# An attention and mixture-of-experts kernel: planned engine orders with new costs and due times, fills and output weights issued later, final gathers issued mid-run

## Chip, core and metric

The kernel runs on one core of one Trainium2 chip. The metric is the device time of one execution in microseconds (us). A core has five engines that run their own instruction streams and meet only at semaphores: TensorE (PE; its weight loads are PEld), VectorE (DVE), ScalarE (ACT), GpSimd (POOL) and SyncE (SP), which here issues DMAs only.

## What is computed

One layer over x with 2048 tokens of 256 features in fp32. Both branches read the same layer-normed x:

```python
def _L0_attn_ref(x, w_qkv, w_o, q_norm_w, q_norm_b, k_norm_w, k_norm_b):
    qkv = x @ w_qkv.T
    qg, k, v = jnp.split(qkv, [2 * H * D, 2 * H * D + KV * D], axis=-1)
    q, gate = jnp.split(qg, 2, axis=-1)
    ...
    q = _layernorm(q, q_norm_w, q_norm_b)
    k = _layernorm(k, k_norm_w, k_norm_b)
    ...
    q = _rope(q, cos, sin)
    k = _rope(k, cos, sin)
    ...
    scores = jnp.einsum('bhqd,bhkd->bhqk', q, k) / math.sqrt(D)
    causal = jnp.tril(jnp.ones((S, S), bool))
    scores = jnp.where(causal[None, None], scores, -jnp.inf)
    attn = jax.nn.softmax(scores, axis=-1)
    out = jnp.einsum('bhqk,bhkd->bhqd', attn, v)
    ...
    out = out * jax.nn.sigmoid(gate)
    return out @ w_o.T

def _L0_ffn_ref(x, w_router, w_fc, w_proj):
    ...
    top_vals, top_idx = jax.lax.top_k(router_logits, TOP_K)
    probs = jax.nn.softmax(top_vals, axis=-1)
    ...
    h = jnp.einsum('nc,ecd->ned', x_flat, w_fc)
    h = jnp.square(jax.nn.relu(h))
    y = jnp.einsum('ned,edc->nec', h, w_proj)
    out = jnp.einsum('nec,ne->nc', y, w_tok)
    ...
xn = _layernorm(x, axis=-1)
x = x + _L0_attn_ref(xn, ...) + _L0_ffn_ref(xn, ...)
```

There are 16 heads over 4 key and value heads of D = 128, and 8 experts of which each token takes two.

## The kernel before

Every product is made of three fp32r matmuls, hi x hi, hi x lo and lo x hi: the operands are split by a ScalarE copy (the high part) and a VectorE subtraction (the low part). Attention runs over four groups g of four heads and, in each, over 16 tiles t of 128 queries. A tile has: projections Q, KV and G; copies out of PSUM (q_take, kv_take); the norm and rotation, shared between VectorE (sumsq, same, rope_b) and GpSimd (tables, swap, rstd); transposes QT and KT with their splits (q_hi, q_lo, k_hi, k_lo); scores in chunks of 512 keys, row maxima (max, lines 1099 to 1107), exp (line 843); for two heads at a time the transposes of probs (turn_probs, line 1263), their split p_hi (line 862) and p_lo (line 1114), and the product with v (pv); then the gate (tanh, inv, gate_scale, GT, og) and the output product OUT, added into acc (out_add, line 1140). acc holds x first and the result at the end.

The experts run on 23 slots of 256 tokens. Routing is computed on VectorE (route_a, route_b, route_c, 31 small steps) from logits transposed by TensorE (L, LT, RANK). Twelve fills copy rows of x into the slot buffer xs in memory (line 602), 32 scatters on GpSimd (line 735) put the normed rows at their slots, xs_load, fc_load and pj_load bring a slot's rows and weights, and y_store writes its result to yb. At the end 32 gathers on GpSimd (line 742) bring each token's two rows back, and comb (line 1167) adds them into acc, weighted: two VectorE instructions a tile.

What runs when is laid down before the kernel is built. `program_steps` lists all steps with their queue, a cost in us, the steps they need and a due time; `plan_program` deals them out: again and again it takes, of all queues' first steps, the one that can start earliest, and among those that can start at once the one that is due first. The result is one fixed order for each engine. Due times of attention come from `due_times`, which walks through groups, tiles and head pairs from DUE["start"]; those of experts from DUE["moe"] in steps of 43.84. They rank steps and make nothing wait on the chip, where only semaphores count.

SBUF is shared by hand: gathered_rows (32 KB a partition) lies over xT_hi and xT_lo; normed x (xn_rows) over the second half of the keys' and values' buffers and others, so kv_take of tile 8 waits for all scatters; the routing's scratch and the constants lie in probs[:, 1, 0], and three of the four logit copies in gate and oT. Wo is loaded into the buffer of the first half of the weights, w_raw; the second half of group 0's weights has its own place (w_raw_1).

## Time and profile before

| | us |
|---|---|
| median of 3 runs | 1650.5 (1647.97 to 1650.75) |
| the profiled execution, whole | 1652.97 |
| its span, first to last instruction | 1650.9 |
| TensorE busy | 1558.7 (94%) |
| VectorE busy | 1318.0 (80%) |
| ScalarE busy | 1154.2 (70%) |
| GpSimd busy | 525.5 (32%) |

Busy times are those of one profiled execution. Ends of matmuls are modelled, so that TensorE's busy share is an upper one. The granted clock of TensorE is given as a share of 2.4 GHz; its other level is 1.2 GHz. Bracketed numbers in rows of a timeline are the idle time of that engine before the instruction and what ended it.

### The profile page before, as it was taken

How to read it: one execution, taken by the hardware profiler on the slowest of the kernel's cores; microseconds unless marked ns; L12 is line 12 of the kernel's file. 1: busy time of each engine (PE TensorE's matmuls, PEld its weight loads, DVE VectorE, ACT ScalarE, POOL GpSimd, SP SyncE). 2: the span in 40 equal slices, each digit the busy share in tenths (PEclk: the TensorE clock that was granted, in tenths of full speed). 3: DMA queues.
4: the chain of work that ended last, by engine and by line, in shares of the span. 5: the costliest groups of instructions: out<-in, count | busy, mean ns of one | idle time of the engine just before them, and what ended most of it. 6: DMA issues, size and time to landing. Idle time of an engine off the chain costs nothing.

```text
span 1650.9 us, 30205 instructions
## 1 busy us (share of the span) xinstructions
PE 1558.7 (94%) x10845; PEld 1387.8 (84%) x10845; DVE 1318.0 (80%) x2872; ACT 1154.2 (70%) x3007; POOL 525.5 (32%) x725
## 2 busy tenths in 40 slices
PE   2699999999999999999999999999999999999987
PEld 1488888888888898888898889888888898888976
DVE  3898778777789888778679988777778988877757
ACT  1477677677777777767677777776777777776654
POOL 2588222211064323121016432221104633312124
PEclk9899999999999999999999999999999999999999
DMA  7012110000110000000011000010011100000014
GB/s 257 20 50 68 43 30 28 11 22 28 42 60 24 12 30 7 25 28 28 22 55 43 18 24 11 28 30 15 16 42 42 32 6 11 5 3 1 1 33 122
DMA packets 46646, 56.67 MB, mean 34 GB/s; under 512 B 4576, under 2 KB 43232, under 8 KB 46304
## 3 DMA queue, kind: packets, MB, share of 16 engines
q1 hardware_dynamic: 43424, 46.34, 9.1%
q0 software_dynamic: 3072, 8.39, 1.6%
q8 instruction: 86, 1.41, 0.4%
q14 instruction: 64, 0.52, 0.1%
HBM read 42.40 MB, written 18.35 MB: 37 GB/s over the span
## 4 chain that ended last, share of the span: by engine, by line
PE 56%; DVE 17%; ACT 12%; POOL 6%; issue 4%; DMA 3%; SPq 1%; POOLq 0%; ACTq 0%; DVEq 0%
PE bank L1183 31%; PE o_bank L1183 13%; PE pt_bank L1263 9%; ACT probs L843 5%; DVE neg_chunk_max L1102 4%; DVE pT_lo L1114 4%; ACT pT_hi L862 3%; POOL gathered_rows L742 2%; DVE t_same L1074 1%; POOL xs L735 1%; DMA w_raw<-in_w_o 1%; ACT gate L853 1%; PE bank L1284 1%; POOL t_swap L721 1%; DVE t_same L1070 1%
## 5 line engine op out<-in xcount | busy, mean ns | idle before, releaser
L1114 DVE TENSOR_TENSOR pT_lo<-pt_bank,pT_hi 128x512 fp32r<-128x512 f32 (+1 forms) x576 | 372.5, 656 | 159.2 <-ACT pT_hi L862 155.6
L843 ACT ACTIVATE probs<-bank,neg_max 128x512 f32<-128x512 f32 (+3 forms) x640 | 397.6, 631 | 123.7 <-DVE neg_max L1107 110.3
L862 ACT ACTIVATE pT_hi<-pt_bank 128x512 fp32r<-128x512 f32 (+1 forms) x576 | 329.9, 581 | 142.4 <-PE o_bank L1183 94.6
L1102 DVE TENSOR_REDUCE neg_chunk_max<-bank 128x1 f32<-128x512 f32 (+3 forms) x576 | 341.1, 617 | 49.3 <-PE bank L1183 42.0
L721 POOL TENSOR_TENSOR t_swap<-qk_raw,table_swap 128x256 f32<-128x256 f32 (+1 forms) x256 | 136.7, 565 | 715.1 <-ACT t_same L807 714.1
L1183 PE MATMUL o_bank<-pT_hi,v_hi 128*128 128x256 f32 x1088 | 340.8, 313 | 5.3 <-ACT oT L874 4.9
L1263 PE MATMUL pt_bank<-ident_f,probs 128*128 128x128 f32 x2176 | 324.2, 275 | 20.4 <-DVE pT_lo L1114 19.1
L1183 PE MATMUL o_bank<-pT_hi,v_lo 128*128 128x256 f32 x1088 | 307.6, 283 | 0.0
L1183 PE MATMUL o_bank<-pT_lo,v_hi 128*128 128x256 f32 x1088 | 307.0, 282 | 0.0
L1263 PEld LDWEIGHTS pt_bank<-ident_f,probs 128*128 128x128 f32 x2176 | 249.8, 141 | 50.1 <-DVE pT_lo L1114 30.5
L1183 PE MATMUL bank<-kT_hi,qT_hi 128*128 128x512 f32 (+3 forms) x640 | 252.5, 395 | 5.2 <-ACT probs L843 3.7
L1183 PE MATMUL bank<-kT_lo,qT_hi 128*128 128x512 f32 (+3 forms) x640 | 233.8, 365 | 0.0
L1183 PE MATMUL bank<-kT_hi,qT_lo 128*128 128x512 f32 (+3 forms) x640 | 233.6, 365 | 0.0
L1183 PEld LDWEIGHTS o_bank<-pT_hi,v_hi 128*128 128x128 f32 x1088 | 208.0, 191 | 10.2 <-ACT oT L874 5.3
L1183 PEld LDWEIGHTS o_bank<-pT_lo,v_hi 128*128 128x128 f32 x1088 | 207.9, 191 | 1.4
L1183 PEld LDWEIGHTS o_bank<-pT_hi,v_lo 128*128 128x128 f32 x1088 | 206.4, 190 | 0.0
L1183 PE MATMUL bank<-w_hi,xT_hi 128*128 128x512 f32 (+1 forms) x384 | 146.0, 380 | 10.6 <-DVE oT L1131 4.2
L1183 PEld LDWEIGHTS bank<-kT_hi,qT_hi 128*128 128x128 f32 x640 | 122.3, 191 | 28.2 <-ACT probs L843 13.2
L705 POOL TENSOR_TENSOR table_same<-ln_w,angles 128x256 f32<-128x256 f32 x64 | 49.7, 776 | 282.1 <-DVE t_same L1074 282.0
L1183 PE MATMUL bank<-w_lo,xT_hi 128*128 128x512 f32 (+1 forms) x384 | 138.8, 362 | 0.0
L1183 PE MATMUL bank<-w_hi,xT_lo 128*128 128x512 f32 (+1 forms) x384 | 138.5, 361 | 0.0
L1183 PEld LDWEIGHTS bank<-kT_hi,qT_lo 128*128 128x128 f32 x640 | 120.7, 189 | 19.0
(168 smaller groups left out, 3024.2 us busy)
## 6 DMA issues: line engine op xcount, KB each, us to landing
rows<-xs SPq DMA_DIRECT2D x23, 256.0 KB, 2.7
expert_raw<-in_w_fc SPq DMA_DIRECT2D x23, 256.0 KB, 3.0
expert_raw<-in_w_proj SPq DMA_DIRECT2D x23, 256.0 KB, 2.7
yb<-rows SPq DMA_DIRECT2D x23, 256.0 KB, 2.1
xs<-in_x SPq DMA_DIRECT2D x11, 512.0 KB, 9.9
w_raw<-in_w_in SPq DMA_DIRECT2D x7, 640.0 KB, 3.9
angles<-in_cos_sin SPq DMA_DIRECT2D x64, 64.0 KB, 1.8
acc<-in_x SPq DMA_DIRECT2D x4, 512.0 KB, 9.3
```

Of the source, the lines that this page charges most:

```text
L705: pool.tensor_tensor(halves(table_same[:]), halves(ln_w[:]), cos_t, ALU.mult)
L721: ins = pool.tensor_tensor(t_swap[:, heads, to], qk_raw[:, heads, of], table_swap[:, i:i + 1, to].to_broadcast([P, count, 64]), ALU.mult)
L735: pool.indirect_dma_start(xs, bass.IndirectOffsetOnAxis(place[:, j, t:t + 1], 0), xn[t], None)\
L742: pool.indirect_dma_start(gathered_rows[:, j, t, :], None, yb, bass.IndirectOffsetOnAxis(place[:, j, t:t + 1], 0))\
L843: act.activation(probs[:, u, h % 2, c * CHUNK:c * CHUNK + width], bank("scores", g, t, h, c)[:, 0:width], ACT.Exp, bias=neg_max[:, u, h % ...
L853: ins = act.activation(gh, gh, ACT.Identity, bias=inv, scale=inv)
L862: act.activation(pT_hi[:, n % PT_RING, 0:width], pt_bank[n % 2][:, 0:width], ACT.Copy)\
L1070: dve.tensor_tensor(t_same[:], t_same[:], t_swap[:], ALU.add).then_inc(both_done, 1)
L1102: dve.tensor_reduce(neg_chunk_max[:, u, h % 2, c:c + 1], scores, AX.X, ALU.max, negate=True)\
L1114: dve.tensor_tensor(pT_lo[:, n % PT_RING, 0:width], pt_bank[n % 2][:, 0:width], pT_hi[:, n % PT_RING, 0:width].bitcast(F32), ALU.subtract) ...
L1183: ins = pe.matmul(out_ap, s, m, start=(start and done == 1), stop=(stop and done == last))
L1263: ins = pe.transpose(pt_bank[n % 2][:, (2 * jj + hh) * P:(2 * jj + hh + 1) * P], probs[:, p, hh, j * P:(j + 1) * P], ident_f[:])
```

## The change

All of it lies in the plan, in what shares memory with what, and in three waits.

- Costs of steps are changed to longer or shorter ones (exp of 512 keys 0.58 to 0.67, tables 3.7 to 4.0, route_a 3.4 to 4.4, scatter and gather 1.1 to 1.27, stats 2.2 to 1.75 and others), and DMAs are modelled as one stream of 330 bytes a nanosecond with 2 us of landing.
- Due times: attention starts at 25.18 (was 45) and takes 0.51 (0.63) a chunk; the experts' stay. So attention's due times end at 1253 (1312), those of the last expert at 1074 (1074).
- SyncE's order at the start: x's first quarter, constants, both halves of the weights, angles, norm weights, then x's other quarters. Wo's split is due 25.13 after the first tile's begin (was 9.5).
- Fill k waits for the rotation tables of tile 1 + k // 3. exp of the second head pair of tile 4 waits for the logits' transposes (was: for all of routing), that of tile 8 for all of routing.
- gathered_rows has 4 tiles in place of 16 and lies over the experts' weights; gathers wait for the last y_store and, from tile 4 on, for the adds of the four tiles before, and no longer for the last projections. Gathers and adds are due from 1118 on, 2.13 apart, the adds 14 later (was 1500).

```diff
-DUE = {"start": 45.0, "per_step": 1.16, "per_chunk": 0.63, "per_tile": 3.1, "scale": 1.0, "qkv": -53.13,
-       "rope": -13.87, "turn": -30.86, "v_lo": -16.14, "gate": 5.0, "inv": 2.8, "turn_gate": 9.45, "og": 6.48,
-       "out": 20.46, "out_add": 12.11, "scores": -12.35, "max": -7.91, "exp": -3.43, "prob_step": 1.94,
-       "pv": 7.88, "p_hi": 2.22, "p_lo": 1.0, "moe": 110.0, "moe_step": 43.84, "moe_evict": -3.9,
-       "route": 29.9, "scatter": 80.39, "next_w": -19.58, "window": 0.02}
+DUE = {"start": 25.18, "per_step": 1.16, "per_chunk": 0.51, "per_tile": 3.1, "scale": 1.0, "qkv": -45.57,
+       "rope": -10.57, "turn": -23.36, "v_lo": -39.5, "gate": 5.04, "inv": 11.03, "turn_gate": 9.45,
+       "og": 6.48, "out": 20.67, "out_add": 12.11, "scores": -12.25, "max": -5.92, "exp": -4.01,
+       "prob_step": 1.94, "pv": 7.88, "p_hi": 2.22, "p_lo": 1.0, "moe": 109.93, "moe_step": 43.84,
+       "moe_evict": -2.71, "route": 29.9, "scatter": 80.39, "next_w": -39.04, "window": 0.02, "wo": 25.13,
+       "scatter_step": 1.35, "comb": 0.0, "comb_step": 2.13}
...
+            add("sp", ("w_load", 0, 1), 0.5, [], 0, 640)
...
-        add("sp fill", ("fill", k), 0.45, [("angle_load", 0, 1)], 12 + 4 * k, 5.0)
+        add("sp fill", ("fill", k), 0.45, [("tables", 0, 1 + k // 3)], 30 + k, 512)
...
-        at = begin[g, 1, 0]
+        at = begin[g, 0, 0] + DUE["wo"]
         add("act wo", ("wo_hi", g), 0.95, [("wo_load", g), ("OUT", g - 1, T - 1) if g else None], at)
...
-                    late = [("route_c",)] if (g, t, p) == (0, 4, 1) else []
-                    add("act S", ("exp", g, t, h, c), 0.15 + w / 1200,
+                    late = [("route_c",)] if (g, t, p) == (0, 8, 1) else [("LT",)] if (g, t, p) == (0, 4, 1) else []
+                    add("act S", ("exp", g, t, h, c), 0.24 + w / 1200,
...
+        at = DUE["moe"] + DUE["moe_step"] * NSLOT + DUE["comb"] + DUE["comb_step"] * t
+        free = ("comb", t - 1) if t >= 4 and t % 4 == 0 else None
         for j in range(2):
-            add("pool ga", ("gather", t, j), 1.1, [("y_store", NSLOT - 1)] + used, 1500 + t, 2.5)
+            add("pool ga", ("gather", t, j), 1.27, [("y_store", NSLOT - 1), free if j == 0 else None], at, 2.0)
...
+        add("dve comb", ("comb", t), 1.05, [("gather", t // 4 * 4 + 3, 1)], at + 14)
...
-                start = 0.0
+                start = due[step] if engine == "sp" else 0.0
...
+        if engine == "sp":
+            transfers = max(transfers, clock[engine]) + lands[step] / BYTES_US
+            done[step] = transfers + LANDING
...
-        with nc.sbuf_tensor("gathered_rows", [P, 2, T, C], F32) as gathered_rows:
...
+        with nc.sbuf_tensor("gathered_rows", [P, 2, 4, C], F32) as gathered_rows:
...
+                    w.wait_ge(tables_done, 2 + a[0] // 3)
...
-                    w.wait_ge(filled, max(fill[product, G - 1, T - 1] for product in ("Q", "KV", "G")))
-                    pool.indirect_dma_start(gathered_rows[:, j, t, :], None, yb,
+                    if t >= 4:
+                        w.wait_ge(acc_done, acc_number["comb", t // 4 * 4 - 1])
+                    pool.indirect_dma_start(gathered_rows[:, j, t % 4, :], None, yb,
```

## Rows read from the trace of the kernel before

**Rows 1.** Table of stretches: from:to, length, busy us by engine, PEclk, DMA share, GB/s

```profile
core 0: us, PE busy (x) PEld busy (x) DVE busy (x) ACT busy (x) POOL busy (x), PEclk, DMA share, GB/s
0.00:10.00 10.00, 0.00 (x0) 0.00 (x0) 1.86 (x9) 1.90 (x5) 0.47 (x7) 1.00 0.59 180
...
0.00:60.00 60.00, 23.91 (x87) 14.82 (x88) 33.13 (x82) 15.04 (x28) 20.75 (x36) 0.94 0.56 188
60.00:100.00 40.00, 29.99 (x196) 24.47 (x196) 33.32 (x95) 21.07 (x66) 26.03 (x34) 0.83 0.09 29
100.00:200.00 100.00, 95.33 (x653) 84.62 (x652) 86.08 (x199) 72.95 (x197) 67.99 (x84) 0.98 0.18 56
200.00:1600.00 1400.00, 1374.13 (x9680) 1233.29 (x9680) 1130.93 (x2432) 1026.08 (x2676) 383.01 (x544) 1.00 0.08 23
450.00:500.00 50.00, 46.57 (x341) 42.18 (x340) 43.33 (x96) 38.27 (x102) 26.35 (x35) 1.00 0.17 52
1595.00:1651.00 56.00, 40.36 (x277) 35.33 (x275) 37.43 (x73) 22.89 (x53) 31.05 (x32) 0.91 0.38 113
1605.00:1615.00 10.00, 5.77 (x25) 5.15 (x26) 6.00 (x13) 0.90 (x2) 7.56 (x9) 0.51 0.37 105
1643.00:1651.00 8.00, 2.79 (x22) 2.35 (x20) 3.19 (x7) 1.01 (x2) 0.00 (x0) 1.00 0.19 61
```

**Rows 2.** Timeline of SyncE and ScalarE, 12 to 42: start, length, instruction

```profile
12.34 10.57 SPq L602 DMA_DIRECT2D xs<-in_x  x12
22.96 0.58 SPq L621 DMA_DIRECT2D w_raw<-in_w_o  x1
...
40.41 1.06 ACT L784 ACTIVATE wo_hi<-w_raw 128x1024 fp32r<-128x1024 f32 x1 [10.86 <-DMA w_raw<-in_w_o]
```

**Rows 3.** Timeline of VectorE and TensorE, 41 to 70: the first two tiles

```profile
41.98 1.29 DVE L961 TENSOR_TENSOR xT_lo<-bank,xT_hi 128x512 fp32r<-128x512 f32 x2 [8.88 <-ACT xT_hi L761]
...
57.78 1.31 DVE L1026 TENSOR_TENSOR w_raw<-w_raw,head_mean 128x640 f32<-128x640 f32 x1
...
55.59 0.63 PE L1235 MATMUL bank<-ident_f,t_same 128*128 128x128 f32 x4 [0.70 <-ACT gate L766]
...
56.69 0.50 PE L1183 MATMUL bank<-w_hi,xT_hi 128*128 128x512 f32 x1 [0.27 <-DVE xT_lo L961]
...
60.57 0.22 PE L1183 MATMUL bank<-kT_hi,qT_hi 128*128 128x128 f32 x1
...
68.40 1.00 PE L1235 MATMUL bank<-ident_f,t_same 128*128 128x128 f32 x4 [0.71 <-DVE t_same L1074]
```

**Rows 4.** Timeline of GpSimd and VectorE, 16 to 31: before the first matmul

```profile
21.42 0.56 POOL L687 TENSOR_SCALAR ln_w<-ln_w 128x128 f32<-128x128 f32 x1 [20.41 <-DMA ln_b<-in_k_b]
...
16.91 0.82 DVE L1022 TENSOR_REDUCE head_sum<-probs 128x5 f32<-128x640 f32 x1 [1.02 <-DMA probs<-in_w_in]
...
26.14 4.36 DVE L955 TENSOR_SCALAR xn_rows<-acc,probs 128x256 f32<-128x256 f32 x8 [7.35 <-POOL probs L683]
```

**Rows 5.** Timelines, a stretch and a group: routing and the scatters

```profile
84.76 1.11 PE L1235 MATMUL bank<-ident_f,t_same 128*128 128x128 f32 x4 [6.65 <-DVE t_same L1074]
...
81.03 1.25 POOL L735 DMA_INDIRECT xs<-xn_rows,place  x1 [2.80 <-DVE place L1001]
...
81.00:161.50 80.50, 74.23 (x498) 65.39 (x499) 72.62 (x177) 59.14 (x166) 69.80 (x82) 0.96 0.16 56
...
L735 POOL DMA_INDIRECT xs<-xn_rows,place x32 | 33.3, 1039 | 10.5 <-issue 6.8 <-DVE place L1001 2.8 <-POOL t_swap L721 0.5
```

**Rows 6.** The tail: timelines, and gathers and adds (ns min/median/max, first to last start)

```profile
1365.27 0.38 SPq L653 DMA_DIRECT2D yb<-rows  x1
...
1607.45 1.00 DVE L1167 SCALAR_TENSOR_TENSOR acc<-gathered_rows,p,acc 128x256 f32<-128x256 f32 x2 [7.29 <-DMA gathered_rows<-yb,place]
...
L742 POOL DMA_INDIRECT gathered_rows<-yb,place x32: 942/946/1160, 1595.7 to 1635.3; - x32
L1167 DVE SCALAR_TENSOR_TENSOR acc<-gathered_rows,p,acc x32: 454/484/486, 1607.4 to 1645.3; 128x256 f32<-128x256 f32 x32
```

**Rows 7.** Who waited for whom: us in total, times, longest

```profile
ACT probs L843 <- DVE neg_max L1107: 110.3, 94, 3.3
```

More of the change, by code:

```diff
@@ L162, in program_steps @@
             if g:
-                add("sp w", ("w_load", g, c), 0.45, [("w_low", g, c - 1) if c else ("wo_lo", g - 1)], at, 3.5)
+                add("sp w", ("w_load", g, c), 0.45, [("w_low", g, c - 1) if c else ("wo_lo", g - 1)], at - 8, 640)
             add("dve w", ("centre", g, c), 2.0, [("w_load", g, c)], at if g else 1.5)
@@ L168, in program_steps @@
         if g:
-            add("sp w", ("wo_load", g), 0.45, [("w_low", g, CT - 1)], begin[g, 0, 0], 3.5)
-        at = begin[g, 1, 0]
+            add("sp w", ("wo_load", g), 0.45, [("w_low", g, CT - 1)], begin[g, 0, 0], 512)
+        else:
+            add("sp", ("wo_load", 0), 0.5, [("w_low", 0, 0)], 0, 512)
+        at = begin[g, 0, 0] + DUE["wo"]
         add("act wo", ("wo_hi", g), 0.95, [("wo_load", g), ("OUT", g - 1, T - 1) if g else None], at)
@@ L178, in program_steps @@
             if n_t >= 2:
-                add("sp angles", ("angle_load", g, t), 0.45, [old(t2, "tables")], b0 + DUE["rope"] - 10, 2.2)
-            add("pool rope", ("tables", g, t), 3.7, [old(t1, "rope_b"), old(t1, "same"), ("angle_load", g, t),
+                add("sp angles", ("angle_load", g, t), 0.45, [old(t2, "tables")], b0 + DUE["rope"] - 15, 64)
+            add("pool rope", ("tables", g, t), 4.0, [old(t1, "rope_b"), old(t1, "same"), ("angle_load", g, t),
                                                      ("ln_tables",)], b0 + DUE["rope"])
@@ L191, in program_steps @@
                 b0 + DUE["rope"])
-            add("dve rope", ("sumsq", g, t), 0.95, [("kv_take", g, t)], b0 + DUE["rope"])
-            add("dve rope", ("same", g, t), 0.85, [("kv_take", g, t), ("tables", g, t), old(t1, "rope_b")],
+            add("dve rope", ("sumsq", g, t), 1.0, [("kv_take", g, t)], b0 + DUE["rope"])
+            add("dve rope", ("same", g, t), 0.93, [("kv_take", g, t), ("tables", g, t), old(t1, "rope_b")],
                 b0 + DUE["rope"])
@@ L839, in _ @@
                     if (g, t, h, c) == (0, 4, 2, 0):
+                        w.wait_ge(filled, fill["LT",])
+                    if (g, t, h, c) == (0, 8, 2, 0):
                         w.wait_ge(routing, routing_total)
```

67 lines of the change are left out of this document (33 added, 34 removed).

## The prediction

> **What bounds the kernel now.** I read one table of stretches first [rows 1], then each weak stretch in its own timeline. By the table TensorE idles 36.1 us of the first 60, 10.0 us from 60 to 100, 4.7 us from 100 to 200, then only 25.9 us in the 1400 us up to 1600, and 15.6 us of the last 56. So there are three kernels here: a head of 200 us with 50.8 us idle, a full middle with 1.9% idle, and a tail. The granted clock adds to both ends (levels 1.2 and 2.4 GHz): 0.83 from 60 to 100 is a third of 40 us at the lower level, 0.51 from 1605 to 1615 is nearly all of it.
>
> **Head, why it idles.** SyncE issues the twelve fills (5.9 MB) from 12.3 to 22.9 us, and the output weights behind them; ScalarE waits 10.86 us for those weights, which land at 40.4 [rows 2]. Behind that wait on ScalarE stand two xT_hi copies and the q, k, v copies, and VectorE idles 8.88 us. The first tile's transposes run at 55.59 and the first scores at 60.57 [rows 3]. Before the fills it is order: the second half of the weights (w_1) is issued behind all of x and lands at 16.9; GpSimd waits 20.41 us for ln_b at the head of its queue, so x_rstd behind it comes late and VectorE idles 7.35 us [rows 4]. Later the routing chain of 31 small VectorE steps stands ahead of tile 2's rotation: TensorE waits 6.65 us at 84.76 [rows 5]. From the first scatter at 81.0 to the last GpSimd is the tight engine: 69.8 us busy in 80.5, of them 33.3 us in 32 scatters, each with some 0.3 us behind it, and 36.5 us in the rotations of five tiles, 7.3 us a tile [rows 5].
>
> **Tail, why it idles.** The last expert's store is out at 1365, yet all 32 gathers start at 1595.7, since their buffer lies over xT and must wait for the last projection [rows 6]. They run to 1636 at 1.28 us apiece, and the 16 weighted adds stand in VectorE's order among the last tile's steps: VectorE waits 7.29 us at 1607.45 with p_lo steps queued behind, TensorE stands, and its clock falls [rows 1, 6].
>
> **The change, part by part.**
> Fills: each group of three now waits for the rotation tables of tiles 1 to 4, so no fill is in flight before the tables of tile 1 exist. The fills' own cost (some 1.5 MB a group; 12.3 to 40.4 moved 5.9 MB beside little else, so 5 to 7 us a group) lies beside attention. Queued behind this wait on SyncE are angle loads (64 KB, a tile ahead of use); wo_load is before it. If an angle load falls behind one group it costs up to 5 us of slack that a tile of 12 us has. The scatters wait for the last fill.
> Loads: w_1 goes ahead of x's last three quarters. Up to and with it there are 512 + 190 + 2 x 640 KB = 2.0 MB; the first 10 us moved 1.8 MB (180 GB/s) [rows 1], so I estimate it at 12 us instead of 16.9. Its centring (0.82 + 0.2 + 0.8 us, begun at 16.91), high and low part (1.15 and 1.4 in the planner) make 4.4 [rows 4], with handovers 5.5: ready at 17.5, I take 18, bounds 15.5 and 21. From there I go by tile 1, whose first projection runs at 56.69 and its transposes at 68.40, 11.7 us later, and by tile 0, which needed 5.0 us from transposes to scores, with 2.5 us of centring another group's weights between: 18 + 11.7 + 2.5 = 32 instead of 60.6 [rows 3].
> That is 28 us, but VectorE had done 33.1 us of work by 60 [rows 1], of which that centring (2.5 us up to 59.1) [rows 3] leaves the head; 30.6 remain, and between 4.8 and 32 it can do about 23 (27 less 4 of unavoidable waits). The 7.6 us over are norms and xT_lo that now lie among the first tiles, where VectorE is 83 to 90% busy [rows 1, 5]. Net 21.
> Routing: its reductions keep their due time while attention's begins 20 us earlier, and its scratch moves from the second to the third and fourth chunk of probs, so only tile 8 (was 4) waits for it. It removes some of the 6.65 us; at worst it comes back ahead of a later tile.
> Second bound of the head, GpSimd: the 80.5 us hold 32 x 1.3 = 41.6 us of scatters with their gaps and 36.5 us of rotations, 97% full [rows 5]. After the change scatters can't begin before tile 4's tables plus a landing, which I put at 72 to 78 (five tables at the pace of 11 to 13 us a tile from 22). Then 41.6 + 3 x 7.3 + half of one more = 67 us, at 97% 69: the last scatter at 141 to 147 instead of 161, 14 to 20 us earlier. Tile 8's copies wait for it. So **head: 20 us**, bounds 12 and 30.
> Output weights' split: due 16 us later against attention; it was the stalled step, and the product that needs it comes 30 us after the first scores. Nothing, and the 10.86 us are in the head's sum.
> Tail: without gathers and adds TensorE's 15.6 us of idle keep the closing chain, the 5.2 us from 1643 on: 10.4 us go, and half of the 5.8 us that ran at the lower clock, 2.9 [rows 1]. Some waits for the p_lo chain stay or return (1 to 2 us). **Tail: 12 us**, bounds 8 and 14. What is late next is the closing chain.
> Mid-run: 16 pairs of adds at 1.00 us [rows 6], 16 us of VectorE, now fall at about tile 11 to 13 of the last group (by the due times, about 1118 + 14 of 1253). VectorE has 269 us idle in the middle [rows 1], 19%. Hidden entirely 0, never hidden 16; at that share of busy time a planner that sees idle time fills it first: I take **3 us lost** (16 x 0.19). 32 gathers, 41 us of GpSimd that is 27% busy there: 0, but a new wait: the first gather of tiles 4, 8, 12 waits for the add of the tile before, with swap and rstd queued behind it on GpSimd; and the adds wait for eight gathers (10 us) with p_lo behind. Bounds 0 and four times the 7.29 us of the tail [rows 6]; I take it inside the 3.
> Next groups' weights: loaded and split later or earlier by 20; the stretch where groups change shows TensorE busy 46.6 of 50 us against 49.1 in the mean of the middle [rows 1], and there are three. Gain 0 to 5; I take 0.
> Orders: all five queues are dealt anew with longer costs for exp (512 wide: 0.58 before, 0.67 now). Visible idle of TensorE in the middle is 25.9 us; better orders can give back 10 of it, worse ones can cost the same again. I take **4 gained**, bounds -15 and +15.
> Sum: 20 + 12 - 3 + 4 = 33 us. The profiled execution took 1652.97 us around a span of 1650.9, the median is 1650.5: 1652.97 - 33 = 1620 for that execution, **1617.5** against the median.
>
> **A rule against it.** In the tail the gathers already run beside these adds: 0.942 us at least, 0.946 median, 1.160 at most [rows 6]. The Trainium skill (SBUF — State Buffer, "SBUF: two separate sides") says that a VectorE instruction with two SBUF inputs and a GpSimd instruction that reads SBUF take a shared port pair in turn, the loser being blocked for the whole instruction. By that rule the adds, mid-run, would hold rotations up for up to their own length; the rows bear out at most 0.2 us of it on a gather.
>
> **Rivals.**
> Head given back (0.14): the first tiles are held by VectorE and GpSimd, not by the loads. For: both over 85% busy from 81 to 161.5 [rows 5]. Against: VectorE was busy 33.1 us of the first 60, GpSimd 20.8 [rows 1]. Head 5, tail 12, adds -3: 1636, range 1630 to 1646.
> Better middle (0.14): the new orders give back 15 to 20 us more, at or below 1603. For: ScalarE waits 110.3 us for row maxima [rows 7]. Against: TensorE idles only 25.9 us there.
> Adds or gathers still late (0.04): if the experts' last store slips to 1500 or later, the tail keeps half of the 12 us and the 3 us lost stay: 1626. Against: 230 us of room [rows 6].
> Blocked port (0.03): each add of 0.48 us [rows 6] holds GpSimd's rotation, 32 x 0.48 = 15.4 us on the path of tiles 11 to 13: 1617.5 + 15.4 = 1633. Against: the median gather of the tail (0.946) is no longer than the shortest (0.942) [rows 6].
> **Slower** (0.09), one mechanism: the row maxima. Their due time moves 2 us later and exp's 0.6 earlier, so the room between them shrinks from 4.5 to 1.9 us. There are 128 head pairs; exp stands on ScalarE ahead of pT_hi, and if each pair costs TensorE 0.26 us (33 / 128) of the 110.3 us in which exp waits now, the gain is gone; at 0.4 us it is 1668. Against: due times only rank what is ready. No net change 0.04.
>
> **How the numbers follow.** The forecast (0.52) spans 1603 to 1630. Range 1596 to 1643: it leaves out half of the better middle (0.07) and no change or slower (0.13). Within 0.2%, about what a measurement of this kernel can tell from no change, 0.04; faster 0.87; slower 0.09.
>
> **What would show it.** Head: no wait of ScalarE for w_raw over 2 us, scores by 35 us, last scatter by 147, idle of TensorE up to 200 under 32 us. Tail: no gather after 1500, clock 1.00 in the last 50 us, idle under 6 us there. Middle: TensorE idle within 10 us of 25.9. Wrong if scores start at 32 and the last scatter is still near 160, or if waits for neg_max grow by tens of us.

## The result, and the profile after

| | before | after |
|---|---|---|
| median of 8 runs each | 1651.04 us (1647.97 to 1653.60) | 1592.03 us (1591.27 to 1592.91) |
| span of the profiled execution | 1650.9 | 1590.8 |
| ratio of the medians | | 0.9643, interval 0.9633 to 0.9654 |

The kernel is 59 us faster. 1617.5 was predicted with a range down to 1596: the sign was right, and the time lies below the range. Where the time went is read as the prediction was made, stretch by stretch. First the kernel after, busy times of its page; the table of stretches follows ([rows 1] are its counterparts).

```profile
PE 1537.8 (97%) x10845; PEld 1383.4 (87%) x10845; DVE 1318.7 (83%) x2872; ACT 1154.7 (73%) x3007; POOL 525.7 (33%) x725
```

```profile
0.00:60.00 60.00, 32.78 (x159) 23.14 (x160) 42.51 (x116) 22.02 (x52) 27.20 (x47) 0.91 0.39 113
60.00:100.00 40.00, 34.18 (x239) 29.20 (x236) 36.88 (x94) 27.46 (x78) 23.03 (x32) 0.96 0.31 108
100.00:200.00 100.00, 98.91 (x697) 89.55 (x695) 85.56 (x201) 76.73 (x207) 66.78 (x81) 1.00 0.20 64
200.00:1550.00 1350.00, 1336.09 (x9496) 1208.60 (x9495) 1131.33 (x2426) 1007.53 (x2626) 408.64 (x567) 1.00 0.10 29
475.00:500.00 25.00, 25.00 (x187) 22.91 (x186) 24.00 (x59) 19.90 (x55) 14.25 (x20) 1.00 0.13 39
1535.00:1591.00 56.00, 50.83 (x360) 45.65 (x358) 33.08 (x57) 31.34 (x74) 0.00 (x0) 0.97 0.03 10
1583.00:1591.00 8.00, 2.87 (x13) 2.55 (x12) 1.81 (x3) 0.64 (x2) 0.00 (x0) 0.79 0.05 16
```

TensorE idles 34.1 us up to 200 (50.8 before), 13.9 us in the middle, 5.2 us in the last 56 (15.6 before). But the number to read is the one in brackets behind its busy time. Both kernels run 10845 matmuls, so their count says how far a kernel has come. The same table, up to three moments at which each has run about as many; first before, then after.

```profile
0.00:200.00 200.00, 149.23 (x932) 123.92 (x933) 152.53 (x374) 109.06 (x290) 114.77 (x153) 0.94 0.27 90
...
0.00:888.00 888.00, 822.29 (x5682) 727.79 (x5682) 703.92 (x1540) 612.83 (x1587) 293.19 (x405) 0.99 0.13 42
...
0.00:1595.00 1595.00, 1518.36 (x10571) 1352.48 (x10572) 1280.54 (x2800) 1131.32 (x2955) 494.42 (x693) 0.99 0.10 32
```

```profile
0.00:200.00 200.00, 165.88 (x1087) 141.89 (x1088) 164.95 (x409) 126.21 (x335) 117.01 (x158) 0.97 0.28 88
...
0.00:844.00 844.00, 803.15 (x5642) 720.57 (x5642) 695.89 (x1534) 606.03 (x1577) 290.19 (x406) 0.99 0.14 43
...
0.00:1547.00 1547.00, 1498.96 (x10561) 1347.75 (x10562) 1293.96 (x2830) 1130.74 (x2953) 525.65 (x725) 1.00 0.12 36
```

At 200 us the kernel after has run 155 matmuls more; at 7.03 per us, the middle's pace (9496 / 1350), that is a lead of 22 us. Half-way, 44 us apart and 40 matmuls (5.7 us) short, the lead is 38. At 1547 against 1595 and 10 matmuls short it is 47, and the spans end 60.1 apart. So **head 22 us, middle 25 us, tail 13 us**, and the middle's gain grows along the run (22, 38, 47), not at one place. The prediction had 20, 1 (4 of orders less 3 of adds) and 12.

The head, in the timelines of SyncE, ScalarE, VectorE, TensorE and GpSimd (start, length, instruction, idle before it and its releaser); they answer to [rows 2 to 5]:

```profile
15.78 0.37 SPq L631 DMA_DIRECT2D w_raw<-in_w_o  x1
...
45.42 0.63 SPq L612 DMA_DIRECT2D xs<-in_x  x1
...
87.02 1.75 SPq L612 DMA_DIRECT2D xs<-in_x  x3
...
21.99 1.06 ACT L795 ACTIVATE wo_hi<-w_raw 128x1024 fp32r<-128x1024 f32 x1 [5.76 <-DMA w_raw<-in_w_o]
...
19.51 1.26 DVE L975 TENSOR_TENSOR xT_lo<-bank,xT_hi 128x512 fp32r<-128x512 f32 x2
20.68 0.82 DVE L1036 TENSOR_REDUCE head_sum<-probs 128x5 f32<-128x640 f32 x1
...
27.51 1.49 DVE L1046 TENSOR_TENSOR w_lo<-probs,w_hi 128x1280 fp32r<-128x1280 f32 x1
...
41.45 0.60 PE L1249 MATMUL bank<-ident_f,t_same 128*128 128x128 f32 x4
...
45.56 0.33 PE L1197 MATMUL bank<-kT_hi,qT_hi 128*128 128x128 f32 x1
...
94.33 1.25 POOL L745 DMA_INDIRECT xs<-xn_rows,place  x1 [2.62 <-DMA xs<-in_x]
...
157.60 0.96 POOL L745 DMA_INDIRECT xs<-xn_rows,place  x1 [0.31 <-issue]
```

The output weights are issued at 15.8 and used at 22.0 instead of 40.4. w_1 is centred at 20.7 only, behind another quarter's statistics and xT_lo, and its low part is done at 29.0. First scores: 45.6 us (60.6 before). The scatters run from 94.3 to 158.6.

The tail, against [rows 6] and [rows 7]: first gathers and adds (ns min/median/max, first to last start).

```profile
L753 POOL DMA_INDIRECT gathered_rows<-yb,place x32: 944/950/1243, 1390.9 to 1464.3; - x32
...
L1181 DVE SCALAR_TENSOR_TENSOR acc<-gathered_rows,p,acc x32: 474/485/987, 1403.3 to 1474.2; 128x256 f32<-128x256 f32 x32
```

Who waited for whom (us in total, times, longest us), also of the middle:

```profile
POOL gathered_rows L753 <- DVE acc L1181: 16.3, 2, 10.4
...
DVE pT_lo L1128 <- ACT pT_hi L876: 95.6, 137, 2.7
ACT probs L857 <- DVE neg_max L1121: 90.6, 74, 3.5
```

The last expert's store, in SyncE's timeline:

```profile
1387.72 0.38 SPq L663 DMA_DIRECT2D yb<-rows  x1
```

No gather is left after 1465. In the middle VectorE waits less for pT_hi than before, whose row is

```profile
DVE pT_lo L1114 <- ACT pT_hi L862: 155.6, 176, 2.3
```

The 90.6 us that exp waits for row maxima were 110.3.

### The profile page after: what moved, and what is told of

The parts are those of the page before. It is cut to its first block, busy times and chain, and to the rows that moved or that the text cites. A ratio compares the mean times of both kernels' runs of the same rounds, so it can differ in the third digit from the quotient of the medians.

```text
span 1590.8 us, 30221 instructions
## 1 busy us (share of the span) xinstructions
PE 1537.8 (97%) x10845; PEld 1383.4 (87%) x10845; DVE 1318.7 (83%) x2872; ACT 1154.7 (73%) x3007; POOL 525.7 (33%) x725
## 4 chain that ended last, share of the span: by engine, by line
PE 76%; DVE 16%; ACT 5%; issue 2%; DMA 1%; SPq 0%; ACTq 0%; DVEq 0%
PE bank L1197 41%; PE o_bank L1197 19%; PE pt_bank L1277 12%; DVE pT_lo L1128 2%; ACT probs L857 2%; DVE neg_chunk_max L1116 2%; PE bank L1249 1%; DVE t_same L1088 1%; PE bank L1298 1%; ACT pT_hi L876 1%; DVE sumsq L1056 1%; PE bank L1264 1%; DVE t_same L1084 1%; DVE t_same L1072 1%; DVE neg_max L1113 1%
## 5 line engine op out<-in xcount | busy, mean ns | idle before, releaser
L857 ACT ACTIVATE probs<-bank,neg_max 128x512 f32<-128x512 f32 (+3 forms) x640 | 397.4, 631 | 96.7 <-DVE neg_max L1121 90.6
L1128 DVE TENSOR_TENSOR pT_lo<-pt_bank,pT_hi 128x512 fp32r<-128x512 f32 (+1 forms) x576 | 369.6, 656 | 98.8 <-ACT pT_hi L876 95.6
L1116 DVE TENSOR_REDUCE neg_chunk_max<-bank 128x1 f32<-128x512 f32 (+3 forms) x576 | 345.6, 618 | 78.1 <-PE bank L1197 66.1
L731 POOL TENSOR_TENSOR t_swap<-qk_raw,table_swap 128x256 f32<-128x256 f32 (+1 forms) x256 | 130.3, 541 | 610.2 <-ACT t_same L818 608.7
L1277 PE MATMUL pt_bank<-ident_f,probs 128*128 128x128 f32 x2176 | 318.5, 274 | 10.9 <-ACT probs L857 6.8
L1197 PE MATMUL bank<-kT_hi,qT_hi 128*128 128x512 f32 (+3 forms) x640 | 248.6, 388 | 2.0 <-ACT probs L857 1.2
```

The costliest lines, as they stand in the source:

```text
L731: ins = pool.tensor_tensor(t_swap[:, heads, to], qk_raw[:, heads, of], table_swap[:, i:i + 1, to].to_broadcast([P, count, 64]), ALU.mult)
L857: act.activation(probs[:, u, h % 2, c * CHUNK:c * CHUNK + width], bank("scores", g, t, h, c)[:, 0:width], ACT.Exp, bias=neg_max[:, u, h % ...
L1116: dve.tensor_reduce(neg_chunk_max[:, u, h % 2, c:c + 1], scores, AX.X, ALU.max, negate=True)\
L1128: dve.tensor_tensor(pT_lo[:, n % PT_RING, 0:width], pt_bank[n % 2][:, 0:width], pT_hi[:, n % PT_RING, 0:width].bitcast(F32), ALU.subtract) ...
L1197: ins = pe.matmul(out_ap, s, m, start=(start and done == 1), stop=(stop and done == last))
L1277: ins = pe.transpose(pt_bank[n % 2][:, (2 * jj + hh) * P:(2 * jj + hh + 1) * P], probs[:, p, hh, j * P:(j + 1) * P], ident_f[:])
```

## The experiments

The planner gives its own last step an end, in the same us as its costs. It is a number of the plan and no time on the chip, but the distance from it to the median (called the gap below) turned out to be the most telling quantity. It is in this table with all runs; "costs" are the five that the change lengthens in the middle (exp 0.15 to 0.24 plus width over 1200, tables 3.7 to 4.0, sumsq 0.95 to 1.0, same 0.85 to 0.93, square 1.15 to 1.23).

| run | exp's cost | other four | plan's end | median us | gap |
|---|---|---|---|---|---|
| after | new | new | 1575.7 | 1592.0 | 16.3 |
| after_searched | new | new | 1574.5 | 1591.0 | 16.5 |
| jig_short | new | new | 1577.8 | 1595.0 | 17.2 |
| jig_long | new | new | 1603.7 | 1625.2 | 21.5 |
| offs_old | new | new | 1608.6 | 1633.4 | 24.8 |
| exp_true_a | new | old | 1562.1 | 1585.3 | 23.2 |
| exp_true_b | new | old | 1562.4 | 1583.9 | 21.6 |
| exp_cost_old_tuned | old | new | 1564.6 | 1599.8 | 35.2 |
| cost_old_tuned | old | old | 1569.9 | 1608.7 | 38.8 |
| cost_old | old | old | 1598.1 | 1639.7 | 41.5 |
| mid_old | old | old | 1602.2 | 1643.6 | 41.4 |
| fills_first | new | new | 1575.7, without the fills' move | 1607.3 | |
| w1_behind_x | new | new | 1575.7, without the load's move | 1591.3 | |
| tail_old | new | new | 1580.2 | 1601.5 | 21.3 |
| head_old_tuned | new | new | 1583.6 | 1615.9 | 32.3 |
| new_mid_only (old head and tail) | new | new | 1588.0 | 1625.3 | 37.4 |
| exp_mid (old head and tail) | new | old | 1582.7 | 1628.2 | 45.5 |
| before | old | old | 1584.2 | 1651.0 | 66.8 |

**The middle taken back.** mid_old takes back costs and attention's due times, cost_old the costs, offs_old the due times.

```diff
-DUE = {"start": 25.18, "per_step": 1.16, "per_chunk": 0.51, "per_tile": 3.1, "scale": 1.0, "qkv": -45.57,
-       "rope": -10.57, "turn": -23.36, "v_lo": -39.5, "gate": 5.04, "inv": 11.03, "turn_gate": 9.45,
+DUE = {"start": 25.18, "per_step": 1.16, "per_chunk": 0.63, "per_tile": 3.1, "scale": 1.0, "qkv": -53.13,
+       "rope": -13.87, "turn": -30.86, "v_lo": -16.14, "gate": 5.0, "inv": 2.8, "turn_gate": 9.45,
...
-                    add("act S", ("exp", g, t, h, c), 0.24 + w / 1200,
+                    add("act S", ("exp", g, t, h, c), 0.15 + w / 1200,
```

> The changed kernel with the middle's planning taken back: step costs of tables, sumsq, same, exp and square, and the due times of attention inside a tile and a chunk (per_chunk, qkv, rope, turn, v_lo, gate, inv, max, exp, next_w and so on) as before; head, tail and the model of DMAs stay. Theory M (the 26 us that the counts put between 200 and 1547 come from orders planned with these costs and due times): 1592 + 26 = 1618 us, range 1610 to 1625. Rival R (they come from what head, tail and the DMA model change for the middle): 1592 to 1598.

> The changed kernel with only the five step costs of the middle taken back (exp 0.24 to 0.15 + w/1200, tables 4.0 to 3.7, sumsq 1.0 to 0.95, same 0.93 to 0.85, square 1.23 to 1.15). Theory C (the longer costs make the orders fit the chip; exp alone was planned 0.09 us short 640 times): most of 26 us is lost, 1610 to 1620. Rival D (the due times do it): 1592 to 1598.

> The changed kernel with only the due times of attention and of the experts' evictions taken back, new costs kept. Theory D (the new due times do it): 1610 to 1620. Theory C (the costs do it): 1592 to 1598. If both this and the kernel with old costs lose, they work only together.

mid_old 1643.62 us (0.9954, 0.9942 to 0.9966), cost_old 1639.65 (0.9932, 0.9908 to 0.9955), offs_old 1633.44 (0.9902, 0.9880 to 0.9925). All three missed what was expected: taking the middle back costs 51.6 us, twice its share of the gain, and each half alone nearly as much (47.6 and 41.4). So the parts don't add up; orders made for one head and one set of costs don't suit another. mid_old in the table of stretches, the same middle and the 25 us where the first group gives way to the second:

```profile
200.00:1550.00 1350.00, 1309.97 (x9162) 1172.10 (x9161) 1093.88 (x2350) 972.80 (x2534) 402.55 (x562) 0.99 0.10 29
...
475.00:500.00 25.00, 23.74 (x154) 20.31 (x154) 19.88 (x45) 17.46 (x49) 10.21 (x15) 0.95 0.06 17
```

9162 matmuls in place of 9496, 154 in place of 187 at the change of groups.

**How much hangs on 0.2 us.** Thirteen due times are moved by 0.2 us, up or down, with two choices of signs.

The first diff is of jig_long, the second of jig_short; each shows six of the thirteen entries, cut out of the lines of `DUE`.

```diff
-"qkv": -45.57, "turn": -23.36, "gate": 5.04, "scores": -12.25, "max": -5.92, "exp": -4.01,
+"qkv": -45.77, "turn": -23.16, "gate": 4.84, "scores": -12.05, "max": -5.72, "exp": -3.81,
```

```diff
-"qkv": -45.57, "turn": -23.36, "gate": 5.04, "scores": -12.25, "max": -5.92, "exp": -4.01,
+"qkv": -45.37, "turn": -23.56, "gate": 5.24, "scores": -12.45, "max": -6.12, "exp": -3.81,
```

> The changed kernel with thirteen of its due times moved by 0.2 us each, up or down; nothing else. The end that plan_program computes for itself goes from 1575.7 to 1603.7. Theory Q (the middle hangs on the particular orders that these due times happen to give, and any shift loses them): 1610 to 1630 us. Rival V (what counts is the direction of the change, later inv, closer max and exp and so on, and 0.2 us is nothing): 1588 to 1596.

> The same, thirteen due times moved by 0.2 us each with other signs, for which plan_program computes an end of 1577.8 (1575.7 in the changed kernel). Theory Q, if the plan's own end tells which orders are good: 1590 to 1600 us. If any shift of orders loses, whatever the plan thinks: 1605 to 1625. Rival V: 1588 to 1596.

jig_long 1625.15 us (0.9851, 0.9834 to 0.9868), jig_short 1594.95 (0.9670, 0.9653 to 0.9686). 0.2 us are worth 33 us in one and 3 in the other, and the plan's end grows by 28.0 and 2.1 us. A due time is no quantity that could be judged by its size; offs_old and cost_old don't show that those values were bad, only that they were not searched for with the rest. So in the runs that follow, where a cost or the whole head is changed, the due times are searched anew for the shortest plan; tail_old, fills_first and w1_behind_x keep those of the kernel after.

**Costs and due times apart, each with its own search.**

cost_old_tuned is the kernel after with the edit of cost_old and searched due times. new_mid_only is the kernel before with that edit the other way round, and the planned costs of gathers and adds raised too (1.1 to 1.27 and 0.8 to 1.05):

```diff
-            add("pool rope", ("tables", g, t), 3.7, [old(t1, "rope_b"), old(t1, "same"), ("angle_load", g, t),
+            add("pool rope", ("tables", g, t), 4.0, [old(t1, "rope_b"), old(t1, "same"), ("angle_load", g, t),
...
-                    add("act S", ("exp", g, t, h, c), 0.15 + w / 1200,
+                    add("act S", ("exp", g, t, h, c), 0.24 + w / 1200,
...
-        add("act MOE", ("square", m), 1.15, [("H", m)], ev)
+        add("act MOE", ("square", m), 1.23, [("H", m)], ev)
```

> The changed kernel with the five old step costs of the middle and due times searched anew for these costs, so that the plan's own end is 1569.9, shorter than the changed kernel's 1575.7. Theory C (a plan on exp costs that are 0.09 us short 640 times can't be kept on the chip: the kernels with old costs ended 41 us behind their plans, those with new ones 16 to 25): 1605 to 1615 us. Rival Q alone (only the plan's end counts): 1582 to 1592.

> The kernel before with its old head (fills, loads, start 45, old DMA model) and old tail, but with the new costs of the middle and due times searched anew for this kernel; the plan's own end is 1588.0. If the middle alone is worth about 26 us as the counts of matmuls say: 1624 us. If it is worth what taking it back cost (51 us): 1600 us. If head and tail are needed for it: 1640 to 1650. By plan's end plus the 16 to 25 us of the kernels with new costs: 1604 to 1613; but the old head's unplanned wait for the output weights adds some 10 us: 1614 to 1623.

cost_old_tuned 1608.73 us (0.9751, 0.9734 to 0.9768): its plan is 5.8 us shorter than that of after, and it is 16.7 us slower; a plan with the old costs promises what the chip doesn't hold. new_mid_only 1625.34 us (0.9857, 0.9840 to 0.9874): the middle alone, in the kernel before, gains 24 to 25 us. That is the share which the counts of matmuls gave, 25 us, from which the adds of the run's middle are already taken off.

**Which cost.** The rows of ScalarE in the kernel after (timeline) show why exp was too cheap:

```profile
92.85 0.59 ACT L876 ACTIVATE pT_hi<-pt_bank 128x512 fp32r<-128x512 f32 x1
93.33 0.69 ACT L857 ACTIVATE probs<-bank,neg_max 128x512 f32<-128x512 f32 x1
93.90 0.21 ACT L857 ACTIVATION_READ_ACCUMULATOR probs<-bank,neg_max 128x1 f32 x1
93.99 0.60 ACT L876 ACTIVATE pT_hi<-pt_bank 128x512 fp32r<-128x512 f32 x1
```

and the kernel before had the same to show for 384 keys:

```profile
91.68 0.58 ACT L843 ACTIVATE probs<-bank,neg_max 128x384 f32<-128x384 f32 x1
92.16 0.19 ACT L843 ACTIVATION_READ_ACCUMULATOR probs<-bank,neg_max 128x1 f32 x1
92.25 0.59 ACT L819 ACTIVATE gate<-bank 128x512 f32<-128x512 f32 x1
```

Lengths overlap; what an instruction costs its engine is the distance to the next start, as long as the next one does not wait. Exp of 512 keys takes 0.57 us and the reading of its row sum 0.09 behind it, 0.66 together (93.99 less 93.33); of 384 keys 0.57 (92.25 less 91.68). The new cost says 0.667 and 0.56, the old 0.577 and 0.47: short by the length of the second instruction. The Trainium skill (Perfetto Trace Analysis, "Optimizing Scalar/DVE Operations") says the same of lengths: the latency that a profile shows holds more than the time in which the engine is busy, as the end of one instruction overlaps with the next; ScalarE's rows agree, 0.59 of length against 0.48 of distance for the copy at 92.85. The run has 640 such steps, of all widths, and the cost is short by 0.09 in each: 57.6 us of ScalarE's work that the old plan didn't have. The other four had no such fault. Tables are five GpSimd instructions, here with the instruction behind them:

```profile
1387.08 0.74 POOL L715 TENSOR_TENSOR table_same<-ln_w,angles 128x256 f32<-128x256 f32 x1 [3.70 <-DVE t_same L1088]
...
1390.90 1.06 POOL L753 DMA_INDIRECT gathered_rows<-yb,place  x1 [0.17 <-POOL table_bias L720]
```

1390.90 less 1387.08, less 0.17 of idle time, is 3.65. This is one of the shorter ones: by the same distance the 64 tables of the kernel after take 3.55 to 4.38 us, median 3.88, mean 3.80, between the old cost of 3.7 and the new one of 4.0. Read in the same way, square (median 1.20, costs 1.15 and 1.23) lies between too, and sumsq (0.92, costs 0.95 and 1.0) and same (0.83, costs 0.85 and 0.93) lie nearer the old costs.

exp_cost_old_tuned is the kernel after with 0.15 for exp as the only other cost, exp_mid the kernel before with 0.24 for exp and, as in new_mid_only, the new planned costs of gathers and adds; due times are searched in both. after_searched is the kernel after, its due times searched further. exp_true_a and exp_true_b keep exp's new cost and take back the others:

```diff
-            add("pool rope", ("tables", g, t), 4.0, [old(t1, "rope_b"), old(t1, "same"), ("angle_load", g, t),
+            add("pool rope", ("tables", g, t), 3.7, [old(t1, "rope_b"), old(t1, "same"), ("angle_load", g, t),
...
-            add("dve rope", ("sumsq", g, t), 1.0, [("kv_take", g, t)], b0 + DUE["rope"])
-            add("dve rope", ("same", g, t), 0.93, [("kv_take", g, t), ("tables", g, t), old(t1, "rope_b")],
+            add("dve rope", ("sumsq", g, t), 0.95, [("kv_take", g, t)], b0 + DUE["rope"])
+            add("dve rope", ("same", g, t), 0.85, [("kv_take", g, t), ("tables", g, t), old(t1, "rope_b")],
...
-        add("act MOE", ("square", m), 1.23, [("H", m)], ev)
+        add("act MOE", ("square", m), 1.15, [("H", m)], ev)
```

> The kernel after with one of the five changed costs taken back, that of the exponentials (0.15 us plus width over 1200 in place of 0.24), and due times searched anew; the plan's own end is 1564.6 us. So far runs with all five new costs ended 16 to 25 us behind their plan, runs with the five old ones 39 to 41. Theory E (the cost of the exponentials alone makes that gap): about 39 us behind the plan, 1603 us. Rival (the gap comes from the other four costs): 16 to 25 us behind the plan, 1581 to 1590 us, which would be faster than the kernel after.

> The kernel before, with its own head and tail, and one cost of its plan made true, that of the exponentials: 0.24 in place of 0.15 us, plus width over 1200, and the middle's due times searched anew with it (the plan's end 1582.7 us; that of the kernel before was 1584.2, so the plan got no shorter to speak of). new_mid_only, with all five new costs, ended 37 us behind its plan; the kernel before 67. Theory E (this one cost makes the difference): 37 us behind the plan, 1620 us, 25 to 35 faster than before. Rival (the other four costs are needed, or the gain lies in the due times): 57 to 67 behind, 1640 to 1650 us.

> The kernel after, with the four small new costs taken back (tables 3.7, sumsq 0.95, same 0.85, square 1.15 us) and only the exponentials' 0.24 kept; due times searched anew, the plan's end 1562.1 us (after: 1575.7). This is the opposite of exp_cost_old_tuned, which ended 35 us behind its plan. Theory E: 16 to 21 us behind the plan, as the kernels with all five: 1578 to 1583 us, faster than the kernel after by 9 to 14. Rival (the four small ones matter as much): 25 to 35 behind: 1587 to 1597.

> As exp_true_a, from a second search that began elsewhere: other due times, nearly the same end of the plan (1562.4 us). It shows how far the plan's own end foretells the time: within 3 us of exp_true_a if it does, 5 to 15 apart if the due times matter in ways that the plan doesn't hold.

> The kernel after with its five new costs, its due times searched further; the plan's end goes from 1575.7 to 1574.5 us only. If the plan's end and the costs say it all: 1591 us, within 2 of the kernel after. If the due times matter in ways that the plan doesn't hold: more than 4 us either way.

exp_cost_old_tuned 1599.83 us (0.9691, 0.9675 to 0.9707): gap 35.2, near the 39 that theory E wanted. exp_mid 1628.17 (0.9871, 0.9849 to 0.9893): gap 45.5, between the two expectations; it is 21 us faster than before and only 3 slower than new_mid_only, so exp's cost with a search brings most of the middle's gain. The kernel before with its old costs and due times searched anew was not run, so what the search alone is worth there isn't shown; the plan's end hardly moves (1582.7 against 1584.2). exp_true_a 1585.30 (0.9612, 0.9591 to 0.9633) and exp_true_b 1583.94 (0.9601, 0.9580 to 0.9621), 1.4 us apart, both faster than the kernel after by 7 to 8 us. Their gap (23.2 and 21.6) is somewhat over theory E's 16 to 21, and so are their times over its 1578 to 1583. after_searched 1591.04 (0.9641, 0.9618 to 0.9665): as the kernel after.

The four searched kernels with the new head and tail make a square. With the other four costs new, exp's cost moves the gap from 35.2 to 16.5; with them old, from 38.8 to 22.4 (mean of a and b): 16 to 19 us by exp. That is the gap and not the time. The times fall by 8.8 us (1599.8 to 1591.0) and by 24.1 (1608.7 to 1584.6), as the plans' own ends move as well, 9.9 us up in the first pair and 7.7 down in the second. A plan whose steps are all as short or shorter and that still ends later (1569.9 against 1562) was searched less well, so a part of the 24.1 is the search. The other four together move the gap by 4 to 6. In time they cost 6.4 us beside exp's new cost, where they lengthen the plan by 12 (1562.2 to 1574.5), but gain 8.9 beside the old one; what they are worth by themselves isn't shown.

The orders can be priced without the search. Take each run's fixed orders and let the planner's own rules run them with exp at 0.24 and nothing else changed: the end moves by 14.0 us in the kernel before (1584.2 to 1598.2), by 15.2 in exp_cost_old_tuned and by 12.3 in cost_old_tuned. Orders that were dealt with 0.24 hardly feel it: with exp at 0.15 their end comes only 1.4 to 1.9 us sooner (after, after_searched, exp_true_a, exp_true_b). So orders made for a cheap exp lean on it where it matters, and 12 to 15 of the 16 to 19 us of gap stand in the planner's own model.

exp_true_b's middle:

```profile
200.00:1550.00 1350.00, 1343.48 (x9573) 1219.43 (x9572) 1129.82 (x2440) 1007.85 (x2640) 410.89 (x567) 1.00 0.10 29
```

and among its waits

```profile
DVE pT_lo L1128 <- ACT pT_hi L876: 114.7, 159, 2.6
```

9573 matmuls in the stretch, 77 more than the kernel after; cost_old_tuned has

```profile
200.00:1550.00 1350.00, 1331.63 (x9400) 1195.52 (x9399) 1117.93 (x2404) 996.10 (x2601) 407.65 (x567) 1.00 0.09 29
```

The wait for pT_hi doesn't follow the order of the times (95.6 in the kernel after, 114.7 here): which wait carries the difference isn't settled.

**The tail taken back**: gathers after the last projection, into a buffer of 16 tiles.

```diff
-            add("pool ga", ("gather", t, j), 1.27, [("y_store", NSLOT - 1), free if j == 0 else None], at, 2.0)
+            add("pool ga", ("gather", t, j), 1.27, [("y_store", NSLOT - 1)] + used, 1500 + t, 2.0)
```

> The changed kernel with the tail taken back: gathered_rows for 16 tiles over xT, gathers behind the last projections and due at 1500, adds behind them; costs 1.27 and 1.05 kept. The prediction's tail term (12 us gained, 3 lost mid-run): 1592 + 9 = 1601, range 1597 to 1605. Rival (mid-run adds cost nothing): 1604. Rival (orders planned around it hide half): 1597.

1601.48 us (0.9709, 0.9686 to 0.9733), 9.5 us slower than after: the 12 of the tail less the 3 of the adds. Its middle runs 23 matmuls more than that of after,

```profile
200.00:1550.00 1350.00, 1336.92 (x9519) 1211.32 (x9518) 1115.53 (x2394) 1006.41 (x2626) 379.21 (x539) 1.00 0.08 24
```

which at 7.03 per us is 3.3 us for gathers and adds in the run's middle, in one profiled execution each and with orders dealt anew.

**The head taken back**, in whole and in two parts. In fills_first and w1_behind_x only SyncE's order changes.

```diff
+    fills = [("fill", k) for k in range(FILLS)]
+    rest = [step for step in order["sp"] if step[0] != "fill"]
+    at = rest.index(("wo_load", 0))
+    order["sp"] = rest[:at] + fills + rest[at:]
...
-                    w.wait_ge(tables_done, 2 + a[0] // 3)
```

```diff
+    sp_order = order["sp"]
+    sp_order.remove(("w_load", 0, 1))
+    sp_order.insert(sp_order.index(("x_load", 3)) + 1, ("w_load", 0, 1))
```

> The kernel after, with one part of its head undone: all twelve fills of xs stand on SyncE's queue just ahead of the load of the output weights, and a fill no longer waits for the rotation tables; every other engine's order is that of the kernel after. Theory H (most of the head's lead is the fills taken out of the way of the output weights): the load of the output weights, issued at 15.8 and used by ScalarE's L795 at 22.0 us in the kernel after, would land behind the fills' traffic, ScalarE would stand at L795 until about 40 us as it did in the kernel before ([rows 2]: 10.86 us of a wait), and the run ends 10 to 20 us later, at 1602 to 1612 us. Rival: those transfers share the DMA engines so that the output weights come a few us later only, and the orders behind have slack for it: 1592 to 1595 us.

> The kernel after, with the load of the second weight chunk, w_load(0, 1), issued behind the four quarters of the first x tile; all other orders are those of the kernel after. The prediction gave the early load of this chunk a part of the head's gain. In the kernel after its centring on VectorE ran at 20.7 us only, behind the row statistics and xT_lo, so the load may have had slack: theory A: 0 to 4 us later, 1592 to 1596 us. Rival: the load lands behind x and the chain of the first projection moves with it by 5 us or more: 1597 us or above.

> The kernel after with the whole head of the kernel before (order of the loads, fills ahead of the output weights, second chunk and tables late, routing unsplit, and the old model of the DMA queues), the middle and the tail as in the kernel after, and the middle's due times searched anew for this head. The plan's own end is 1583.6 us, 7.9 above that of the kernel after (1575.7). Prediction's price of the head: 20 us, so 1612 us. Rival 1 (the tuned orders make up for most of the head): plan plus the slip of 16 to 25 us seen in all kernels with the new costs, 1600 to 1609 us. Rival 2: plan plus slip plus the fills' stall, which the old model doesn't plan: 1610 to 1625 us.

fills_first 1607.34 us (0.9739, 0.9723 to 0.9756), 15.3 slower than after, as theory H had it. Its SyncE and ScalarE, and its first 200 us:

```profile
13.17 9.73 SPq L615 DMA_DIRECT2D xs<-in_x  x12
22.94 0.58 SPq L634 DMA_DIRECT2D w_raw<-in_w_o  x1
...
40.15 1.06 ACT L798 ACTIVATE wo_hi<-w_raw 128x1024 fp32r<-128x1024 f32 x1 [23.89 <-DMA w_raw<-in_w_o]
...
0.00:200.00 200.00, 152.37 (x981) 129.54 (x981) 151.94 (x379) 113.90 (x302) 112.71 (x153) 0.96 0.26 86
```

The output weights come at 40.15 again, and ScalarE stands for 23.89 us. By 200 us 106 matmuls fewer have run than in the kernel after (1087), 15.1 us at 7.03 per us: the loss is all there. w1_behind_x 1591.33 us (0.9644, 0.9627 to 0.9660): nothing is lost. The load goes out at 10.5 instead of 3.7 us, and VectorE centres w_1 at 20.1 instead of 20.7. head_old_tuned 1615.85 us (0.9787, 0.9771 to 0.9804): 23.8 us slower than after, 16 of which the plan doesn't see (gap 32.3 against 16.3). The fills ahead of the output weights are two thirds of the head. The other 8.5 us (ln_b's load, the routing's place, the due times) were not taken apart.

## Why the prediction was right or wrong

**Head, 20 predicted, 22 by matmuls, 23.8 by the run.** The size and the main cause, fills ahead of the output weights, hold. The way there missed at several steps. "Ready at 17.5, I take 18" for w_1: 29.0, since VectorE had another quarter's statistics and xT_lo ahead of it. So the early load of w_1 was worth nothing (w1_behind_x). Scores at 32: 45.6, outside the 35 that was named. They came 15.0 us earlier, while the lead is 22: the matmuls of norms and logits, which stood among the first tiles before, ran ahead of the scores (159 by 60 us, 87 before [rows 1]). That is a part of the difference only: up to the first scores 113 matmuls have run instead of 91, and 22 matmuls are 3 of the 7 us. That the 7.6 us of work that were to be given back are a part of why scores were late is read from this, not tried by a run. The wait for w_raw is 5.76 and not under 2 us, the idle time up to 200 34.1 and not under 32.

**Second bound of the head.** The last scatter was to start by 147 and started at 157.6; the first was put at 72 to 78 and came at 94.3, because the tables of tile 4 let the last three fills go at 87.0 only: tile 1's tables began 21 us behind tile 0's (40.9 against 19.7) and not 11 to 13. Yet TensorE is busy 98.9 of the 100 us from 100 to 200. GpSimd's late scatters bound nothing; calling them a bound of the head was wrong.

**Tail, 12 predicted, 13 by matmuls, 9.5 with the adds' 3 by the run.** No gather after 1500: they end at 1465. The clock is 0.97 and not 1.00 in the last 56 us (also in the last 50, for which 1.00 was named), with 0.79 in the last 8; the idle time is 5.2 us, under the 6 named. The experts' last store slipped from 1365 to 1388, with room left.

**Adds mid-run, 3 lost:** 3.3. Their new wait of GpSimd for the adds of four tiles before exists (16.3 us, 10.4 the longest) and costs nothing that the counts show beside that.

**Next groups' weights, 0:** the stretch from 475 to 500 is full (25.00 of 25). No run has that alone.

**Orders: this is the step that failed.** "I take 4 gained, bounds -15 and +15": it is 24 to 25 us in new_mid_only, beyond the upper bound. (The head's 23.8, this and the tail's 9.5 add up to the 59 us. Seen from the kernel after the middle has no single price: 51.6 us with the old due times, 16.7 with old costs and a new search.) Three things were wrong in it. (1) The bound was drawn from TensorE's visible idle time, 25.9 us, "better orders can give back 10 of it". In the stretch from 200 to 1550 the kernel before reads

```profile
200.00:1550.00 1350.00, 1324.24 (x9333) 1188.76 (x9333) 1092.49 (x2358) 992.59 (x2589) 376.48 (x535) 1.00 0.08 24
```

Idle time goes from 25.8 to 13.9, 12 us, but matmuls from 9333 to 9496, 163, which is 23 us. The rest is in the busy time, as two stretches show that begin and end at about the same counts, before and after:

```profile
222.00:1595.00 1373.00, 1347.73 (x9492) 1209.63 (x9492) 1110.32 (x2389) 1004.55 (x2620) 376.09 (x535) 1.00 0.08 23
...
200.00:1547.00 1347.00, 1333.09 (x9477) 1205.86 (x9476) 1129.02 (x2422) 1004.53 (x2618) 408.64 (x567) 1.00 0.10 29
```

For 15 matmuls less (2.1 us) the stretch is 26 us shorter: 11.4 us of that are idle time and 14.6 busy time, at a granted clock of 1.00 in both. So busy time holds waiting too, and idle time was no upper bound. The busy time of the weight loads would have done: from 200 to 1550 it goes from 1188.76 to 1208.60, 1.7% more, as the matmuls do. The Trainium skill (Perfetto Trace Analysis, in the note at its head) says that matmul busy time is a bad metric, because matmuls are pipelined, and names the busy share of LDWEIGHTS in its place; this pair of rows agrees. (2) The costs were read as longer, not as truer. The trace of the kernel before had shown 0.57 where its plan said 0.47 (above), off by 57.6 us over the run; the prediction never set the two beside each other. (3) "Due times only rank what is ready" was used to say that they matter little. jig_long shows that 0.2 us can shift a run by 33 us.

**Rivals.** The better middle (0.14, at or below 1603) is what happened, with more than the 15 to 20 us it named. The kernel is not slower by row maxima: exp waits 90.6 us for them, not 110.3 [rows 7]. The head was not given back, and the adds were not late.

**Blocked port.** 15.4 us were named as its price. Beside gathers the adds keep their 0.48 us. Where GpSimd runs tables or swaps they don't; VectorE and GpSimd in the kernel after:

```profile
1424.51 1.86 DVE L1181 SCALAR_TENSOR_TENSOR acc<-gathered_rows,p,acc 128x256 f32<-128x256 f32 x2
...
1467.66 2.71 DVE L1181 SCALAR_TENSOR_TENSOR acc<-gathered_rows,p,acc 128x256 f32<-128x256 f32 x4
...
1473.45 1.24 DVE L1181 SCALAR_TENSOR_TENSOR acc<-gathered_rows,p,acc 128x256 f32<-128x256 f32 x2
...
1424.48 0.73 POOL L718 TENSOR_TENSOR t_swap<-ln_bs,angles 128x256 f32<-128x256 f32 x1
...
1468.24 0.81 POOL L720 TENSOR_TENSOR table_bias<-table_bias,t_swap 128x256 f32<-128x256 f32 x1
1472.42 2.45 POOL L731 TENSOR_TENSOR t_swap<-qk_raw,table_swap 128x256 f32<-128x256 f32 x4 [3.38 <-ACT t_same L818]
```

Two adds take 1.00 us elsewhere [rows 6]. Here two take 1.86, four 2.71 (2.0 elsewhere) and two 1.24: 1.8 us longer in all. The prediction had it the other way round, the adds holding GpSimd: the four swaps at 1472.42 take 2.45 us and 1.98 where no add runs beside them (at 1446.23), 0.5 us longer. So the mechanism was seen, at an eighth of the price and mostly on VectorE, and inside the 3.3 us of the adds. The Trainium skill (SBUF — State Buffer, "SBUF: two separate sides") says that a VectorE instruction with two SBUF inputs and a GpSimd one that reads SBUF take the shared port pair in turn. These rows agree with it; the gathers, whose median is 0.950 us and was 0.946 before [rows 6], show none of it. That the overlap is the cause is read from the rows, not tried by a run.

**Left open.** The gap of 16 to 17 us between plan and chip that stays with the new costs, and of 22 with the other four as before, was not taken apart; nor which wait on the chip a too cheap exp turns into. Each searched kernel but two pairs comes from one search, and how much searches of the same costs differ is seen only there (1.4 us in exp_true_a and b, 1.0 in after and after_searched). The larger gaps with the old head and tail (37.4 for new_mid_only) hold the fills' stall and the tail, which their plan doesn't see.
